# Perceiver block: token tiles walk the mixing layer and the expert routing inside the attention loop

## The edit

Each token tile, once its four batches are done, takes the remaining steps one at a time inside the attention loop: at fixed batch numbers (WO_AT = 7, TURN_AT = 8, ..., RANKS_AT = 13, then every fourth) the loop also makes this tile's output product, layer norm, mixing product, row norm, logits, top two and ranks, in free columns of the banks that hold the scores. The mixing layer is one group of four accumulating products, with the weights prepared ahead, in place of two products, two copies and three products; the sigmoids become tanh forms. Tiles 6 and 7 are finished after the loop and behind the first slot tiles. The table has a fixed place for each expert (8 blocks of 128 rows each, and one empty block), cleared early by four large stores; POOL stores each tile's rows to their places by index. SyncE loads whole blocks of the table as slot tiles, with the block number in a register. The numbers are named by three plans: 3 slot tiles after token tile 4, 2 more after tile 5, and the other 18 after tile 7. The residual product of the last stage moves behind slot tile 5. There are five buffers for keys and values instead of four, and the loads of expert weights are issued later.

```diff
-TABLE_ROWS = TOPK * TOK
+BLOCKS = E * (TOK // 128)
+TABLE_ROWS = (BLOCKS + 1) * 128
+CLEAR_ROWS = 5
+CLEAR_PARTS = ((0, 4), (4, 7), (7, 10), (10, 13))
...
-KV_BUFS, CTX_BUFS = 4, 3
+KV_BUFS, CTX_BUFS = 5, 3
+STAGES = ((4, 3), (5, 2), (NT - 1, SLOT_TILES - 5))
...
+        C_WO, C_TURN, C_MIX = slice(257, 257 + D), slice(257, 257 + 128), slice(257, 257 + D + 1)
+        C_V, C_GATE = slice(257, 257 + D), slice(257 + D, 257 + D + 1)
+        C_LOGITS, C_RANKS, C_COUNTS = slice(400, 408), slice(416, 424), slice(432, 440)
+        WO_AT, TURN_AT, MIX_AT, ROW_TURN_AT, LOGITS_AT, RANKS_AT = 7, 8, 9, 10, 11, 13
...
+            blocks = table.rearrange("(n p) r -> n p r", p=128)
+            sp.wait_ge(table_cleared, 16 * len(CLEAR_PARTS))
+            stored = 0
+            for k, (last_tile, tiles) in enumerate(STAGES):
+                sp.wait_ge(plan_ready, k + 1)
+                for i in range(stored, last_tile + 1):
+                    sp.wait_ge(rows_stored[i], 16 * TOPK)
+                stored = last_tile + 1
+                for s in range(first_slot_tile[k], first_slot_tile[k + 1]):
+                    if s >= SLOT_BUFS:
+                        sp.wait_ge(slot_turned, s - SLOT_BUFS + 1)
+                        sp.wait_ge(meta_kept, s - SLOT_BUFS + 1)
+                    number = sp.value_load(tile_block[0:1, s:s + 1], min_val=0, max_val=BLOCKS)
+                    sp.dma_start(slot_sb[s % SLOT_BUFS][:], blocks[bass.ds(number, 1)].rearrange("n p r -> (n p) r")
+                                 ).then_inc(slot_in[s % SLOT_BUFS], 16)
...
+            def tile_root(nth, i):
+                pool.wait_ge(tile_var_ready[nth], i + 1)
+                pool.tensor_tensor(tile_rstd[:, nth, i:i + 1], tile_var[:, nth, i:i + 1], minus_half[:, 0:1], ALU.pow
+                                   ).then_inc(tile_root_ready[nth], 1)
...
+            def store_rows(i):
+                pool.wait_ge(top_tanh_ready, i + 1)
+                for c in range(TOPK):
+                    own(pool.tensor_scalar(rows_tok[:, i, c, D:D + 1], top_tanh[:, i:i + 1], (0.5, -0.5)[c], 0.5,
+                                           ALU.mult, ALU.add))
+                pool.wait_ge(rows_normed, i + 1)
+                pool.wait_ge(slot_ready, i + 1)
+                if i == 0:
+                    pool.wait_ge(table_cleared, 16 * len(CLEAR_PARTS))
+                for c in range(TOPK):
+                    pool.indirect_dma_start(table, bass.IndirectOffsetOnAxis(slot_at[:, i, c:c + 1], 0),
+                                            rows_tok[:, i, c, :], None).then_inc(rows_stored[i], 16)
...
+            for b in range(B):
+                if at(b, MIX_AT + 1) is not None:
+                    edges(at(b, MIX_AT + 1))
+                if at(b, RANKS_AT + 1) is not None:
+                    count_experts(at(b, RANKS_AT + 1))
                 if b + 2 < B:
                     last_key(b + 2)
+                if b >= 1:
                     keep_last(b - 1)
+                if at(b, MIX_AT + 1) is not None:
+                    mix_residual(at(b, MIX_AT + 1))
+                if b % BPT == 2 and b + BPT < B:
                     queries(b // BPT + 1)
+                if b % BPT == 0 and b >= BPT:
+                    residual(b // BPT - 1)
+                if at(b, WO_AT + 1) is not None:
+                    tile_root(0, at(b, WO_AT + 1))
+                if at(b, MIX_AT + 1) is not None:
+                    tile_root(1, at(b, MIX_AT + 1))
                 if b >= 2:
                     add_heads(b - 2)
                 if b % BPT == 1 and b > BPT:
                     spread_scales(b // BPT - 1)
+                if at(b, RANKS_AT + 2) is not None:
+                    store_rows(at(b, RANKS_AT + 2))
...
+            keep_last(B - 1)
+            residual(NT - 1)
+            tile_root(0, NT - 2)
+            spread_scales(NT - 1)
+            add_heads(B - 2)
+            edges(NT - 2)
+            add_heads(B - 1)
+            mix_residual(NT - 2)
+            count_experts(NT - 3)
+            tile_root(1, NT - 2)
+            tile_root(0, NT - 1)
+            mix_residual(NT - 1)
+            store_rows(NT - 3)
+            edges(NT - 1)
+            count_experts(NT - 2)
+            tile_root(1, NT - 1)
+            store_rows(NT - 2)
...
+            pool.wait_ge(planes_cleared, 16 * TOPK)
+            for s in range(STORED):
+                if s == 1:
+                    count_experts(NT - 1)
+                    store_rows(NT - 1)
+                store_outputs(s)
...
             head_normalise(1)
+            for b in range(B):
+                softmax(b)
                 if b == 0:
                     head_features(1, o_bank[:, 0:384])
+                if at(b, TURN_AT + 1) is not None:
+                    unturned(at(b, TURN_AT + 1), s_bank[3][:, C_TURN])
+                if at(b, MIX_AT + 1) is not None:
+                    take_mix(at(b, MIX_AT + 1), s_bank[3])
+                if at(b, ROW_TURN_AT + 1) is not None:
+                    row_features(at(b, ROW_TURN_AT + 1), s_bank[3][:, C_TURN])
                 if b >= 1:
                     turned(b - 1)
+                if at(b, RANKS_AT + 1) is not None:
+                    top_weights(at(b, RANKS_AT + 1))
+            turned(B - 1)
+            unturned(NT - 2, s_bank[3][:, C_TURN])
             act.activation(table_loader[:], minus_half[:, 0:1], ACT.Silu)
+            take_mix(NT - 2, s_bank[3])
+            top_weights(NT - 3)
...
             for s in range(SLOT_TILES):
+                if s == 0:
+                    row_features(NT - 2, bank[4][:, C_TURN])
+                if s == 2:
+                    row_features(NT - 1, bank[4][:, C_TURN])
                 if s + 1 < SLOT_TILES:
                     slot_features(s + 1)
                 act.wait_ge(gate_half_done, s + 1)
                 act.activation(silu_sb[s % 2][:], bank[s % 2][:], ACT.Silu).then_inc(silu_ready, 1)
                 if s + 1 < SLOT_TILES:
                     gate_weights(s + 1)
+                if s == 0:
+                    unturned(NT - 1, bank[4][:, C_TURN])
+                if s == 1:
+                    take_mix(NT - 1, bank[4])
+                    top_weights(NT - 2)
+                if s == 3:
+                    top_weights(NT - 1)
...
+            def output_product(i, dst):
+                pe.wait_ge(att_ready, i + 1)
+                pe.matmul(dst[:, C_WO], att_ft[:, tile(i)], w_sb[:, W_O], start=True, stop=True).then_inc(wo_done, 1)
+            def turn_normed(i, dst):
+                pe.wait_ge(normed, i + 1)
+                pe.transpose(dst[:, C_TURN], norm_tok[:, i, :], ident[:]).then_inc(turn_done, 1)
+            def mix(i, dst):
+                pe.wait_ge(u_ready, i + 1)
+                pe.wait_ge(mix_w_ready, 5)
+                pe.matmul(dst[:, C_MIX], u_ft[i % 2][:], mix_u[:], start=True, stop=False)
+                pe.wait_ge(edges_ready, i + 1)
+                pe.matmul(dst[:, C_MIX], first_ft[i % 2][:], mix_first[:], start=False, stop=False)
+                pe.matmul(dst[:, C_MIX], last_ft[i % 2][:], mix_last[:], start=False, stop=False)
+                pe.matmul(dst[:, C_MIX], next_ft[i % 2][:], mix_next[:], start=False, stop=True).then_inc(mix_done, 1)
+            def turn_rows(i, dst):
+                pe.wait_ge(rows_normed, i + 1)
+                pe.transpose(dst[:, C_TURN], rows_tok[:, i, 0, 0:D], ident[:]).then_inc(row_turn_done, 1)
+            def gate_logits(i, dst):
+                pe.wait_ge(gate_in, 16)
+                pe.wait_ge(row_ft_ready, i + 1)
+                pe.matmul(dst[:, C_LOGITS], row_ft[i % 2][:], gate_sb[:], start=True, stop=True).then_inc(logits_done, 1)
+            def ranks(i, dst):
+                pe.wait_ge(side_ready, SIDE)
+                pe.wait_ge(chosen_ready, i + 1)
+                if counted(i):
+                    pe.matmul(dst[:, C_COUNTS], ones[:], chosen_before[:, i + 1, :], start=True, stop=True)
+                pe.matmul(dst[:, C_RANKS], ones[:], chosen_before[:, i, :], start=True, stop=False)
+                pe.matmul(dst[:, C_RANKS], before[:], chosen[:, i, :], start=False, stop=True).then_inc(ranks_done, 1)
             for b in range(B):
                 if b + 1 < B:
                     scores(b + 1)
+                    if at(b, WO_AT) is not None:
+                        output_product(at(b, WO_AT), s_bank[1])
+                    if at(b, LOGITS_AT) is not None:
+                        gate_logits(at(b, LOGITS_AT), s_bank[1])
+                    if at(b, TURN_AT) is not None:
+                        turn_normed(at(b, TURN_AT), s_bank[3])
+                    if at(b, MIX_AT) is not None:
+                        mix(at(b, MIX_AT), s_bank[3])
+                    if at(b, ROW_TURN_AT) is not None:
+                        turn_rows(at(b, ROW_TURN_AT), s_bank[3])
+                    if at(b, RANKS_AT) is not None:
+                        ranks(at(b, RANKS_AT), s_bank[1])
```

(239 more changed lines are left out.)

502 lines of the change are left out of this document (191 added, 311 removed).

## The computation

```python
x = x + xattn(layernorm(x), ctx)               # 16 heads of 8, projection wo, bias bo
u = layernorm(x)
xf = concat([u[:, :1], u[:, 1:] @ WB.T]);  xb = concat([u[:, 1:] @ WBf.T, u[:, -1:]])   # along time
gamma = sigmoid(xf @ w1.T + xb @ w2.T + b)
x = x + gamma * (xf + xb) + (1 - gamma) * u
h = layernorm(x);  logits = h @ gate_kernel
weights, experts = top_k(logits, 2);  weights = softmax(weights)
x = x + sum_k weights_k * (silu(h @ w0[e_k]) * (h @ w1[e_k])) @ wo[e_k]
```

## Baseline

| | before |
|---|---|
| median of 3 runs | 255.37 us (253.65 to 255.68) |
| the profiled execution | 253.65 us, span 251.9 us |
| busy share of the span | PE 86%, DVE 61%, ACT 55%, POOL 49% |
| mean granted clock of TensorE | 0.96 of full |
| granted clock, 120 to 130 and 150 to 160 us | 0.83 and 0.50 |

### One profiled run, no edit

One profiled execution on the slowest core, in us unless ns is written; L12 is line 12 of the kernel. 1 busy time (PEld: TensorE's weight loads), 2 busy tenths in 40 slices (PEclk: granted clock), 3 DMA queues, 4 the chain that ended last, 5 costly groups with the idle time before them and its releaser, 6 DMA issues.

```text
span 251.9 us, 6393 instructions
## 1 busy us (share of the span) xinstructions
PE 217.8 (86%) x2107; PEld 176.8 (70%) x2107; DVE 154.2 (61%) x501; ACT 138.3 (55%) x420; POOL 123.2 (49%) x258
## 2 busy tenths in 40 slices
PE   7799999999999999997499971678989898899980
PEld 6567778777777777775256750368978788898970
DVE  2888777786868687775273768434535344436812
ACT  2588888798989979898024222124444444334400
POOL 2764554646363736243435132664556566564403
PEclk9999999999999999999979985599999999999997
DMA  6696060504139000000000008021111111212052
GB/s 199 232 330 234 7 208 3 191 20 139 74 75 304 0 4 4 0 4 0 3 0 1 3 0 167 8 53 29 24 42 39 32 40 43 39 31 38 13 167 86
DMA packets 12610, 18.17 MB, mean 72 GB/s; under 512 B 1824, under 2 KB 8228, under 8 KB 12579
## 3 DMA queue, kind: packets, MB, share of 16 engines
q1 hardware_dynamic: 10738, 14.64, 18.5%
q0 software_dynamic: 1408, 2.58, 4.7%
q10 hardware_dynamic: 432, 0.54, 0.6%
HBM read 14.07 MB, written 4.01 MB: 72 GB/s over the span
## 4 chain that ended last, share of the span: by engine, by line
PE 66%; DVE 12%; DMA 5%; issue 4%; another core or an unknown queue 4%; POOL 4%; ACT 1%; DVEq 1%; POOLq 1%; SPq 0%; ACTq 0%
PE bank L905 11%; PE bank L752 11%; PE bank L742 9%; PE bank L724 8%; PE bank L782 7%; PE bank L915 6%; PE bank L726 5%; DMA pt_sb<-planes 2%; PE bank L759 2%; DVE stats L969 1%; DMA vec_sb<-vectors 1%; POOL row_in_tile L523 1%; PE bank L833 1%; DMA slot_sb<-table,slot_row 1%
## 5 line engine op out<-in xcount | busy, mean ns | idle before, releaser
L602 ACT ACTIVATE p_sb<-bank,neg_max 128x257 f32<-128x257 f32 x128 | 59.1, 475 | 15.8 <-DVE neg_max L1044 15.8
L905 PE MATMUL bank<-slot_ft,w_now 128*128 128x128 f32 x368 | 48.1, 277 | 5.2 <-issue 4.8
L1044 DVE TENSOR_REDUCE neg_max<-bank 128x1 f32<-128x257 f32 x128 | 46.7, 418 | 6.4 <-PE bank L742 6.0
L905 PEld LDWEIGHTS bank<-slot_ft,w_now 128*128 128x128 f32 x368 | 44.6, 192 | 6.8 <-issue 6.3
L611 ACT ACTIVATE pt_sb<-bank 128x512 f32<-128x512 f32 x64 | 35.0, 612 | 0.3 <-PE bank L752 0.3
L536 POOL DMA_INDIRECT planes<-y_sb,y_row x21 | 21.3, 1013 | 26.6 <-DVE slot_meta L1219 19.2
L456 POOL TENSOR_TENSOR o_half<-o_masked 128x64 f32<-128x64 f32 x32 | 10.2, 320 | 48.7 <-DVE o_masked L1073 48.7
L752 PE MATMUL bank<-ident,p_sb 128*128 128x128 f32 x256 | 33.3, 273 | 0.8 <-ACT pt_sb L611 0.8
L1265 DVE TENSOR_TENSOR hid_ft<-silu_sb,bank 128x512 f32<-128x512 f32 x23 | 15.8, 685 | 27.9 <-remote 13.0
L653 ACT ACTIVATE slot_ft<-bank 128x128 f32<-128x128 f32 x23 | 6.4, 278 | 43.2 <-PE bank L894 39.3
L752 PEld LDWEIGHTS bank<-ident,p_sb 128*128 128x128 f32 x256 | 28.9, 141 | 1.4 <-ACT p_sb L602 1.1
(11 more groups left out here) (179 smaller groups left out, 320.2 us busy)
## 6 DMA issues: line engine op xcount, KB each, us to landing
w_sb<-w SPq DMA_DIRECT2D x8, 512.0 KB, 4.7
ctx_sb<-ctx_keys SPq DMA_DIRECT2D x7, 512.0 KB, 4.2
wo_sb<-wo SPq DMA_DIRECT2D x8, 256.0 KB, 5.4
table<-rows_tok SPq DMA_DIRECT2D x2, 520.0 KB
planes<-zero_rows SPq DMA_DIRECT2D x2, 512.0 KB, 7.1
pt_sb<-planes SPq DMA_DIRECT2D x4, 256.0 KB, 4.9
out<-norm_tok SPq DMA_DIRECT2D x2, 256.0 KB, 2.3
x_tok<-x SPq DMA_DIRECT2D x1, 448.0 KB, 4.8
```

The lines of the kernel that those rows point to most:

```text
L602: act.activation(p_sb[b % 2][:, g, :], s_bank[g][:, 0:SKV], ACT.Exp, bias=neg_max[b % 2][:, g:g + 1], accum_out=sum_last[:, 0, b, g:g + 1] ...
L905: last = pe.matmul(bank[2 * m + s % 2][:, tile(c)], w01_now[s % 2][:, m, tile(c)], slot_ft[s % 2][:], start=True, stop=True)
L1044: dve.tensor_reduce(neg_max[b % 2][:, g:g + 1], s_bank[g][:, 0:SKV], AX.X, ALU.max, negate=True).then_inc(max_ready, 1)
```

## On the chip

Run time went up by 14.0%.

The changed kernel takes 290.72 us (median of 12 runs, 288.92 to 295.18); the kernel before took 254.97 us beside it. The ratio is 1.140, with a 95% interval of 1.137 to 1.143: 36 us slower, where 8 us faster was forecast. Three of the changed kernel's runs (293.4 to 295.2 us) had a lower granted clock (0.87 against 0.89) and are left out of the ratio. The profiled execution took 289.93 us, with a span of 288.1 us.

The account below looks back on a forecast made before the run. The prediction took PE to bound the attention loop before the change and DVE after it. Its terms, -33 + 18 + 4 + 3 = -8 us, gave 247 us, range 237 to 257.

Parts of the forecast that it names:

- PE bounds the loop, and some 44 us of hops lie behind it.: Attention loop: PE busy all 20 us from 60 to 80 us; then 44 us of hops before the first expert product.
- 11 us in place of the 44, 33 us saved.: Between last weighing of values and first expert product: nearly all hops for six tiles and the slot search go.
- DVE becomes the limit, +3 us a tile, +18 us.: Attention loop: about 3 us of DVE work plus root waits exceed its free time; 16 to 17 us a tile.
- The root waits: Attention loop: DVE stands through two powers of 0.59 us and their hops on POOL, near 3 us a tile.
- seven products at 0.29 us: Attention loop: PE gains seven float32 products a tile, about 1.8 us, priced from one output product.
- The last stage gives back 7 us: Among the slots: residual and tile 7's products +4 us of PE; later plans and wait for stored rows about +3.
- The way to slower.: Attention loop: POOL waits between scores and exponentials, +4.5 us a tile; last stage stalls 6 more: 262 us; slower 0.14.

## Afterwards

### Why the prediction was wrong

**The main cause.** The attention loop grew by 48.3 us in its last 24 batches (80.8 to 129.0 us, six token tiles), because each tile's walk is a chain over four in-order engines, and each step of it stands in a queue with attention's work. (A walk is what one token tile does inside the loop, from the output product to its ranks; edges are the small copies on POOL that its mixing product needs.) Four kernels take it apart, and the steps add up:

| what | loop, us | added |
|---|---|---|
| kernel before | 80.8 | |
| with all the walk's work as dummy work, no waits between engines | 101.1 | 20.4 |
| the real walk, edges early on POOL, inverse roots left out | 104.0 | 2.9 |
| the same with the roots on POOL | 115.1 | 11.1 |
| the changed kernel, edges behind the scale spread on POOL | 129.0 | 13.9 |

The first step has PE's dummy products just ahead of the probability transposes; the second holds all the rest of the change. So in this order work costs 20.4 us, and waiting with what comes with it 27.9 us. The largest part that one edit gives back is the order of POOL's queue: with the edge copies and the count of experts ahead of the 1.91 us scale spread, and nothing else changed, the kernel took 274.8 us in place of 290.7.

The granted clock is part of the last step. Over this loop it was 1.00 before the change and in the kernels of the next two rows, 0.99 with the roots and POOL's order changed, and 0.91 in the changed kernel. For the same 1056 products PE was busy 96.8 us at 0.99 and 104.5 us at 0.91. So of the 13.9 us some 7.7 are products that ran longer, and 6.2 are time in which PE stood.

**"PE bounds the loop, and some 44 us of hops lie behind it."** Right for the kernel before. In the changed one PE is busy 104.5 of 129.0 us and no longer bounds it.

**"11 us in place of the 44, 33 us saved."** The middle fell from 43.9 to 8.0 us, 35.9 saved. But the last weighing of values ended 6.4 us later after the last batch's first exponential, so the two together saved 29.5. DVE stood 4.26 us there for a small copy of sums on POOL, queued behind two row stores, and the layer norm of tile 6 took 1.93 us in place of 0.35 beside POOL's scale spread. The prediction had no term for that.

**"DVE becomes the limit, +3 us a tile, +18 us."** This is the step that failed. The loop grew by 8.0 us a tile, and to the last batch's first exponential by 51.0 in place of 18. DVE was not the limit either: it was busy 82.6 of 129.0 us. Its own work was sized well, 3.4 us a tile more (62.1 to 82.6 us) for "about 3". But the sum let work vanish in an engine's free time. The whole walk as dummy work without waits cost 3.4 us a tile (the kernel took 278.1 us, 22 more than before); DVE's side steps alone made the kernel take 270.5 us (14 more), with DVE busy 18.54 of 20 us, and PE's, ACT's and POOL's alone 270.9 us (15 more). The root waits, set at near 3 us a tile, cost 1.9 (11.1 us in the loop; with the roots left out the kernel took 261.4 us in place of 274.8). That the 20.4 us of work lie near the 18 is chance, since the 18 held the root waits. And the sum had nothing for a step that is not ready when its consumer's queue comes to it, 2.3 us a tile with the clock that fell: at one mixing product PE stood 2.10 us, DVE behind it 3.71 us and ACT behind DVE 3.45 us. A small slip besides: seven products at 0.29 us are 2.0 us and not 1.8.

The Trainium skill, page "PSUM — Partial Sum Buffer", section "Engine vs sequencer instructions", says that the queues of ScalarE, VectorE and GpSimd are strict first in, first out. The trace agrees: the edge copies had their input at 112.84 us and began at 115.58, behind the scale spread of 1.91 us.

**"The last stage gives back 7 us" (tile 7's products, the residual, the plans and one wait for rows).** It gave back 14.7. Slot tiles 0 to 4 took 34.3 us from turn to turn (185.45 to 219.78) against 14.4 before, and 7.94 us of that was PE waiting for the load of slot tile 5, behind tile 7's walk, the third plan and two stores. With the slot tiles freed of that wait, the stage from the first expert product on was 5.9 us shorter; the other 8.8 us stayed. Two things are in them, and no run prices them apart: the steps of tiles 6 and 7 between the slot tiles, and the granted clock, 0.52 in the first 10.2 us of the stage against 1.00 before the change. In those 10.2 us PE was busy 7.79, and eight expert products took 2.07 us in place of 1.06 to 1.16; half of the 7.79 us, some 4 us, is an estimate of what the clock cost. Ahead of that stage PE had been busy 4.9 of 11.9 us and then 4.4 of 8.0. Against that, slot tiles 5 to 22 now follow each other at 3.0 us in place of 3.3, in a kernel in which POOL no longer gathers them.

**The way to slower.** The prediction named it: waits on POOL between scores and exponentials. It priced it at 4.5 us a tile and 262 us in all; the loop grew by 8.0 us a tile. The largest piece in POOL's queue was the scale spread, not the indirect stores it had named. The stores matter too: moving them behind the roots (276.9 us, no gain) cut DVE's waits for the first root from 8.0 to 4.0 us, but PE's waits for the edge tiles grew from 1.5 to 7.5 us behind them.

**What stays open.** The 20.4 us of work are more than PE's seven products (about 11 us by the prediction's price), and DVE's share and the rest (12.2 and 13.8 us alone) do not simply add. Which of PE, ACT and POOL makes the 13.8 was not tried. The changed kernel also came to batch 7, ahead of any step of a walk, 2.8 us later than the kernel before (37.93 against 35.14 us); no run says why.

### What to carry to other kernels

Before moving a chain of small steps into a full loop, write down for each step which queues it crosses, and what stands ahead of it there when its input is ready. A late step stops PE and everything queued behind it, so add such waits to the price of the work. Count the clock too: here it was lower where PE stood more (0.91 against 0.99 over the same products). Put small steps that others wait for ahead of long ones with slack (here one reorder on GpSimd gave 15.9 us), and look at what the moved step stands ahead of now: two stores taken out of one wait came to stand before another, and gave nothing. An engine that is "free" for 3 us a tile can't take 3 us of dependent steps with round trips to another engine: two waits a tile for an inverse root cost 13.4 us in all.

### What the runs showed of the hardware

The four score products of a batch, each of 32 rows by 257 columns, took 0.72 us together as eight pieces. With ordinary 128-row products between them, parts of two, four and two pieces took 0.70 us each. Moving the inserted products out from between them made one kernel take 270.9 us in place of 289.5, with 19.9 us less busy time of PE at the same clock. The Trainium skill, page "TensorE: Matmul & The Clock Gate", section "The mechanism", says that products in different row groups of the array overlap; the trace agrees for neighbours in the queue, and shows the loss when others are put between them.

A slot tile's rows came by a plain load with the block number in a register, in place of an indirect load that took POOL 0.98 us each (23 of them, 22.6 us). An inverse root of one column took POOL 0.56 us, and DVE stood 0.66 us for it even where POOL was free.

One DVE step, the subtraction and scaling of 128x128 values of a layer norm, took 0.35 us for seven tiles and 1.93 us for the eighth. That one began 0.06 us after POOL's 1.90 us scale spread and ended with it. With POOL's order changed it was 1.93 us again, begun 0.05 us after the same spread. No run takes the two apart.
